# Group means of two weight matrices by rounded high and low parts on TensorE

## The diff under test

W_v's chunks 0 to 3 keep the 32-bit product. For chunks 4 to 11 (W_k and W_q) ScalarE also writes the magnitudes rounded to fp32r, VectorE subtracts these from the unrounded ones into a low part, and TensorE makes two fp32r products that add up in the same bank. GpSimd makes an fp32r copy of the matrix of equal entries once. The mean of chunk 3 stays behind the first quarter of the first value products, those of chunks 4 to 11 each move one place back in TensorE's order: chunk 11 now stands behind the first key product.

```diff
--- before.py
+++ after.py
@@ -72,6 +72,8 @@
 BESIDE = {(kind, b, i): n for kind, b, n in (("v", 2, 4), ("k", 2, 4), ("k", 3, 2)) for i in range(4)}
 BESIDE["v", 3, 1] = 8
 
+MEAN_BEHIND = {("v", 1, 0): 7, ("v", 1, 1): 8, ("v", 1, 2): 9, ("v", 1, 3): 10, ("k", 0, 0): 11}
+
 RAW = {TURN["k", b, i]: (b - 2) * G + i for b in (2, 3) for i in range(G)}
 FIRST_RAW = min(RAW)
 assert sorted(RAW) == list(range(FIRST_RAW, len(ROTATED)))
@@ -141,6 +143,7 @@
         k_lo = sb("k_lo", [P, G, BLK], F32R)
         run_max = sb("run_max", [P, G, HG, TQ], F32)
         hidden_t = sb("hidden_t", [P, STRIP], F32)
+        mean_of_r = sb("mean_of_r", [P, P], F32R)
 
 
 
@@ -154,6 +157,7 @@
         xq_hi, xq_lo = xq[:, 0], xq[:, 1]
         x_second = rope_t[:].rearrange("p a s t -> p (a s) t")
         w_parts = [(wv_hi, wv_lo), (wk_hi, wk_lo), (wq_hi, wq_lo)]
+        abs_hi, abs_lo = k_hi[:, 0:G, :], k_lo
 
         ident_zeroed, rows_zeroed, head_rows_set = sem("ident_zeroed"), sem("rows_zeroed"), sem("head_rows_set")
         q_hi_stored, q_lo_stored = sem("q_hi_stored"), sem("q_lo_stored")
@@ -164,6 +168,7 @@
         rope_loaded, rope_own_loaded = [sem(f"rope_loaded{j}") for j in range(2)], sem("rope_own_loaded")
         abs_done, sign_done, mean_ready, signed, mask_done = (
             sem("abs_done"), sem("sign_done"), sem("mean_ready"), sem("signed"), sem("mask_done"))
+        abs_hi_done, abs_lo_done, mean_parts_set = sem("abs_hi_done"), sem("abs_lo_done"), sem("mean_parts_set")
         quant_done, w_hi_done, w_lo_done = sem("quant_done"), sem("w_hi_done"), sem("w_lo_done")
         x_hi_done, x_lo_by_dve, x_lo_by_pool = sem("x_hi_done"), sem("x_lo_by_dve"), sem("x_lo_by_pool")
         prod_ready, values_copied = sem("prod_ready"), sem("values_copied")
@@ -380,6 +385,8 @@
 
                 nc.gpsimd.memset(mean_of[:], 0.5 / QGRP).then_inc(consts, 1)
                 nc.gpsimd.memset(ones[:], 1.0).then_inc(ones_set, 1)
+                pool.wait_ge(consts, 1)
+                nc.gpsimd.tensor_copy(mean_of_r[:], mean_of[:]).then_inc(mean_parts_set, 1)
                 nc.gpsimd.memset(ident[:], 0.0).then_inc(ident_zeroed, 1)
                 pool.wait_ge(ident_zeroed, 1)
                 nc.gpsimd.affine_select(out=ident[:], in_=ident[:], compare_op=ALU.not_equal, fill=1.0, base=0,
@@ -409,11 +416,21 @@
 
             @block.tensor
             def _(pe):
-                def mean_magnitudes(n):
-                    pe.wait_ge(abs_done, n + 1)
+                def mean_of_parts(n):
+                    pe.wait_ge(mean_parts_set, 1)
+                    pe.wait_ge(abs_hi_done, n - KC + 1)
 
                     at_least(pe, signed, n - 3)
                     at_least(pe, mask_done, n - 3)
+                    to = ps[:, 4 + n % 4, :]
+                    nc.tensor.matmul(to, mean_of_r[:], abs_hi[:, n % 4, :], start=True, stop=False)
+                    pe.wait_ge(abs_lo_done, n - KC + 1)
+                    nc.tensor.matmul(to, mean_of_r[:], abs_lo[:, n % 4, :], start=False, stop=True).then_inc(mean_ready, 1)
+
+                def mean_magnitudes(n):
+                    if n >= KC:
+                        return mean_of_parts(n)
+                    pe.wait_ge(abs_done, n + 1)
                     nc.tensor.matmul(ps[:, 4 + n % 4, :], mean_of[:], w_abs[:, n % 4, :], start=True,
                                      stop=True).then_inc(mean_ready, 1)
 
@@ -524,13 +541,11 @@
                         last = part(("v", 0, t), k)
                         if k == KC - 1:
                             last.then_inc(prod_ready, 1)
-                    if k == 0:
-                        mean_magnitudes(KC - 1)
-                    mean_magnitudes(KC + k)
+                    mean_magnitudes(KC - 1 + k)
                 for product in PRODUCTS[TB:]:
                     multiply(product)
-                    if product[0:2] == ("v", 1):
-                        mean_magnitudes(2 * KC + product[2])
+                    if product in MEAN_BEHIND:
+                        mean_magnitudes(MEAN_BEHIND[product])
                 assert slot(NM + G - 1) == 2 * S3
                 turn_back(G - 1)
 
@@ -544,6 +559,11 @@
 
                     at_least(act, w_lo_done, n - 3)
                     nc.scalar.activation(w_abs[:, n % 4, :], w_raw(n), ACT.Abs, scale=2.0).then_inc(abs_done, 1)
+                    if n >= KC:
+
+                        if n >= 2 * KC:
+                            act.wait_ge(mean_ready, n - 3)
+                        nc.scalar.activation(abs_hi[:, n % 4, :], w_raw(n), ACT.Abs, scale=2.0).then_inc(abs_hi_done, 1)
                     nc.scalar.activation(w_sign[:, n % 4, :], w_raw(n), ACT.Sign).then_inc(sign_done, 1)
 
                 def high_weights(n):
@@ -667,6 +687,14 @@
 
             @block.vector
             def _(dve):
+                def low_magnitudes(n):
+                    dve.wait_ge(abs_hi_done, n - KC + 1)
+
+                    if n >= 2 * KC:
+                        dve.wait_ge(mean_ready, n - 3)
+                    nc.vector.tensor_tensor(abs_lo[:, n % 4, :], w_abs[:, n % 4, :], abs_hi[:, n % 4, :].bitcast(F32),
+                                            ALU.subtract).then_inc(abs_lo_done, 1)
+
                 def scale_and_mask(n):
 
                     dve.wait_ge(mean_ready, n + 1)
@@ -753,6 +781,8 @@
                         low_weights(n - 1)
                     if n == 1:
                         low_tokens(0, 0)
+                    if KC <= n + 1 < NW:
+                        low_magnitudes(n + 1)
                     if n == 9:
                         dve.wait_ge(hidden_loaded, 16)
                         nc.vector.tensor_scalar(mask[:], hidden_t[:].unsqueeze(1).to_broadcast([P, HG, STRIP]), LOWEST,
```

## The program it belongs to

```python
wg = w.reshape(O, g, GROUP_SIZE)                      # groups of 128 inputs
scale = jnp.clip(jnp.mean(jnp.abs(wg), axis=-1, keepdims=True), EPS)
wn = wg / scale
q = jnp.where(wn > THRESHOLD, 1.0, jnp.where(wn < -THRESHOLD, -1.0, 0.0))
return (q * scale).reshape(O, I)
...
q = split_heads(_bitlinear(x, w_q))
k = split_heads(_bitlinear(x, w_k))
v = split_heads(_bitlinear(x, w_v))
```

## Baseline

| what | before |
|---|---|
| median of 3 runs (lowest, highest) | 287.7 us (286.55, 290.13) |
| profiled execution: its time, its span | 285.89 us, 284.1 us |
| spans of the 8 cores | 280.6 to 284.1 us |
| PE busy | 270.0 us (95%) |
| DVE busy | 197.5 us (70%) |
| ACT busy | 135.4 us (48%) |
| POOL busy | 123.8 us (44%) |

### Its profile

One profiled execution on the slowest core, in us unless ns is written; L12 is line 12 of the kernel. 1 busy time (PEld: TensorE's weight loads), 2 busy tenths in 40 slices (PEclk: granted clock), 3 DMA queues, 4 the chain that ended last, 5 costly groups with the idle time before them and its releaser, 6 DMA issues. The chain is left out here.

```text
span 284.1 us, 5465 instructions; the slowest of 8 cores (280.6 to 284.1 us)
## 1 busy us (share of the span) xinstructions
PE 270.0 (95%) x2051; PEld 215.2 (76%) x2051; DVE 197.5 (70%) x313; ACT 135.4 (48%) x238; POOL 123.8 (44%) x116
## 2 busy tenths in 40 slices
PE   8899999989999999999999999999999989999990
PEld 8477677888777777778877787778777678999970
DVE  1595678969975899886554999799898656431235
ACT  1775784156625212323147667576773655333320
POOL 2327777599841537899300232050321114432214
PEclk9999999999889999999999999999999999999997
DMA  5995199978199943449999999999700000000001
GB/s 78 299 292 147 35 322 260 376 290 302 15 313 245 292 107 137 158 168 277 343 283 334 325 327 350 330 345 331 264 2 2 1 0 3 0 0 2 0 1 74
DMA packets 17578, 52.80 MB, mean 186 GB/s; under 512 B 1968, under 2 KB 2480, under 8 KB 15280
## 3 DMA queue, kind: packets, MB, share of 16 engines
q1 hardware_dynamic: 17552, 52.46, 59.0%
HBM read 33.58 MB, written 18.87 MB: 185 GB/s over the span
## 5 line engine op out<-in xcount | busy, mean ns | idle before, releaser
L728 DVE TENSOR_TENSOR pj_run_max<-ps,pj_run_max 128x896 f32<-128x896 f32 (+11 forms) x44 | 38.9, 884 | 13.1 <-PE ps L485 11.7
L1318 DVE TENSOR_TENSOR at_acc<-at_probs,at_acc 128x896 f32<-128x896 f32 (+13 forms) x56 | 45.0, 803 | 3.9
L1253 ACT ACTIVATE at_probs<-ps 128x1024 f32<-128x1024 f32 (+7 forms) x64 | 37.2, 621 | 21.4 <-PE ps L1022 19.8
L437 PE MATMUL ps<-wv_hi,xt_hi 128*128 128x512 f32 x64 | 30.4, 475 | 0.4 <-POOL xt_lo L346 0.2
L437 PE MATMUL ps<-xt_hi,wk_hi 128*128 128x512 f32 x64 | 27.6, 431 | 0.8 <-issue 0.8
L990 POOL TENSOR_TENSOR wv_lo<-v_all,wv_lo 128x256 fp32r<-128x256 f32 x15 | 14.3, 952 | 32.2 <-ACT wv_lo L1297 32.2
L365 POOL TENSOR_TENSOR pj_rotated<-pj_rotated,pj_turned 128x512 f32<-128x512 f32 (+1 forms) x20 | 24.8, 1242 | 7.6 <-DVE pj_turned L717 7.1
L590 ACT ACTIVATE pj_k_hi<-pj_rotated 128x512 fp32r<-128x512 f32 x16 | 10.1, 630 | 34.5 <-POOL pj_rotated L365 34.5
L437 PE MATMUL ps<-wv_lo,xt_hi 128*128 128x512 f32 x64 | 25.6, 399 | 0.0
L1464 DVE SCALAR_TENSOR_TENSOR v_all<-ps,s_gu,v_all 128x256 f32<-128x256 f32 x15 | 7.3, 484 | 26.3 <-PE ps L1148 24.7
L437 PE MATMUL ps<-wv_hi,xt_lo 128*128 128x512 f32 x64 | 25.5, 398 | 0.0
(11 more groups left out here) (163 smaller groups left out, 602.1 us busy)
## 6 DMA issues: line engine op xcount, KB each, us to landing
parts<-pj_k_hi SPq DMA_DIRECT2D x32, 256.0 KB, 6.0
xt_hi<-parts SPq DMA_DIRECT2D x5, 1024.0 KB, 10.3
xt_lo<-parts SPq DMA_DIRECT2D x5, 1024.0 KB, 11.6
parts<-pj_run_max SPq DMA_DIRECT2D x1, 4096.0 KB, 20.6
parts<-pj_k_lo SPq DMA_DIRECT2D x16, 256.0 KB, 5.4
v_all<-w_t SPq DMA_DIRECT2D x12, 256.0 KB, 7.8
x_raw<-x_t SPq DMA_DIRECT2D x6, 512.0 KB, 8.6
wk_lo<-parts SPq DMA_DIRECT2D x3, 1024.0 KB, 12.7
```

The lines of the kernel that those rows point to most:

```text
L437: last = nc.tensor.matmul(to, lhs, rhs, start=(k == 0 and n == 0), stop=(k == KC - 1 and n == 2))
L728: nc.vector.tensor_tensor(there, here, there, ALU.max).then_inc(max_taken, 1)
L1253: nc.scalar.activation(to, here[:, :, :, seen(e)], ACT.Exp, scale=SCALE).then_inc(exp_done, 1)
L1318: nc.vector.tensor_tensor(a, p, a, ALU.add).then_inc(added, 1)
```

## Expected

The prediction took PE, 95% busy, to bound the kernel, with DVE's new loop making PE wait: about +3 us instead of -3.3 us, a little taken off for DVE's idle time, so 287.7 + 3 = 290.7 us, range 285.5 to 294.0.

## Measured

Change in run time: +2.5%.

The kernel after takes 295.5 us (median of 4 runs, 294.11 to 296.56) beside 287.89 us for the kernel before on the same chip: ratio 1.0253, 95% interval 1.0173 to 1.0334, so about 7.3 us slower. The forecast was 290.7 us with a range to 294.0 us; the time lies above it.

The account below looks back on a forecast made before the run.

Parts of the forecast that it names:

- the price of the loop: Seven rounds, third chunk of first value tiles to second key product: about +3 us instead of -3.3 us.
- PE bounds the kernel here, so 3.3 us spared on PE lie on its path: Around the change PE is 95% busy; eight chunks each give back 0.41 us, 3.3 us in all, on PE's path.
- The new subtraction closes a loop through VectorE and PE waits in each round: Chunk n's second product needs DVE's subtraction, behind scaling n-1, which needs PE's mean n-1; PE's round would be 3.2 us.
- A round is 3.6 to 4.2 us: DVE-PE loop: scale and mask 1.2, weights' low part 1.3, subtraction 0.6 to 1.3, second product with hand-overs 0.45 us.
- +3 us over the rounds, and rotations 1 us later still: Seven rounds cost about +3 us; W_q's last chunk, behind the first key product, delays DVE's rotations some 1 us more.
- rounds of 4.2 us and rotations late giving 294 us or more: Slower case: if rounds take 4.2 us or more and rotations start late too, the kernel takes 294 us or more.
- Later stages run on PE and do not give this back: Stages after the rounds run on PE, so the time lost before them stays lost; no size given.
- The later places of the means: Priced through W_q's last chunk, now behind the first key product: DVE goes over to the rotations some 1 us later.

## Afterwards

### Why the prediction was wrong

Main cause of the measured outcome: the new subtraction on VectorE, which stands in a loop with PE and in that loop also waits for GpSimd. PE cannot finish the mean of a chunk before VectorE's subtraction for that chunk, and VectorE makes that subtraction only after scaling with PE's mean of the chunk before. The steady rounds take 4.19 us where PE's took 3.62 us; over all seven rounds from the scaling of chunk 4 to that of chunk 11 the mean on VectorE is 31.09 / 7 = 4.44 us instead of 25.25 / 7 = 3.61 us (21.01 to 46.26 us before, 23.11 to 54.20 us after). PE waits 7.8 us, the rotations of the keys start at 58.55 instead of 50.30 us, and the rest of the kernel takes the same 234 us behind that start. With subtraction and low product left out, the kernel takes 1.0043 times the time of before instead of 1.0253: these two are 6.0 us of the 7.3 us.

The step that failed is the price of the loop: the prediction put +3 us on its rounds and nothing on its entry, at chunk 4; the trace has 5.8 us and 2.1 us. The steps one by one:

- **PE bounds the kernel here, so 3.3 us spared on PE lie on its path.** Wrong. This was read from a PE that is 95% busy and shows few waits. With 5.1 us taken off PE, means at their old places, no subtraction and only the eight roundings on ScalarE left of what was added, the kernel took 1.0025 times as long as before (0.9988 to 1.0061). The trace of before had shown the reason:

```profile
44.22 1.02 PE L417 MATMUL ps<-v_all,mean_of 128*128 128x512 f32 x2
...
53.27 0.39 PE L437 MATMUL ps<-xt_hi,wk_hi 128*128 128x512 f32 x1
```

```profile
46.26 0.68 DVE L674 SCALAR_TENSOR_TENSOR pj_run_max<-ps,pj_run_max 128x512 f32<-128x512 f32 x1
...
50.90 0.68 DVE L707 TENSOR_TENSOR pj_rotated<-ps,pj_rope_t 128x512 f32<-128x512 f32 x1
```

PE began the mean of chunk 11 at 44.22 us, it takes 0.87 us, and VectorE came to it at 46.26 us: the means were ahead of their consumer. The PSUM bank that the fourth key product needs was free at 51.58 us (50.90 + 0.68, when the first rotation's multiplication by the cosine ended) and PE took it at 53.27 us, a slack of 1.7 us. More than that could not be won on PE before this bank. In the run with 5.1 us less on PE, PE took the bank at 52.60 us, 0.7 us earlier than before, since the rotations started 0.9 us later; not even the 0.7 us shows in the time.
- **The new subtraction closes a loop through VectorE and PE waits in each round.** Right: eight waits, 7.8 us. With the subtraction put ahead of the scaling, every instruction kept, PE's wait on it fell to 0.2 us and the time to 1.0172 (1.0141 to 1.0203). That interval overlaps the one of the kernel after (1.0173 to 1.0334), so what the loop through PE costs by itself, some 2.3 us, is less sure than that it was opened.
- **A round is 3.6 to 4.2 us: low part of the weights 1.3 us, new subtraction 0.6 to 1.3 us, hand-over 0.45 us.** The range held the steady round at its end, 4.19 us, but this is in part luck, as errors of the terms cancelled. The low part of the weights took 0.60 us from start to start, not 1.3: GpSimd was idle when it began. The new subtraction took 1.79 us, more than its upper value, and the hand-over 0.59 us. The 1.3 us came from the low part in the kernel before, which began 0.46 us after a GpSimd multiplication of 1.31 us and took 1.39 us:

```profile
35.63 1.31 POOL L337 TENSOR_TENSOR v_all<-v_all,pj_run_max 128x512 f32<-128x512 f32 x1 [1.90 <-DVE v_all L676]
```

The new subtraction starts 0.37 us after a GpSimd multiplication of 1.62 us. Of the 0.40 us more, 0.31 us is thus the longer multiplication, which itself begins while the low part of the weights is on VectorE (38.90 us, inside 38.67 to 39.35 us), and 0.09 us the earlier start. With its first operand in PSUM the subtraction took 0.68 us in the middle of the same GpSimd instruction, the round fell to 3.22 us and the time to 1.0105 (1.0036 to 1.0175). The waiting for GpSimd is thus about 4.2 us of the cost; this interval and that of the kernel after just touch, the traces (rotations 5.1 us earlier) leave less doubt. It is not to be added to the 2.3 us above: both runs shorten the same rounds. The Trainium skill has a rule for this, in "SBUF — State Buffer", section "Who interferes with whom": a VectorE instruction with two SBUF inputs contends with a GpSimd instruction that reads SBUF, through a lock that one of them holds at a time, and a VectorE instruction with at most one SBUF input, outside the modes that use both ports, does not. The trace agrees: the subtraction ended 0.54 us after GpSimd's multiplication did, and with one operand in PSUM it was not held up.
- **+3 us over the rounds, and rotations 1 us later still.** This is the step that put the time outside the range. The scaling of chunk 11 came 54.20 - 46.26 = 7.9 us late. Of this, 2.1 us are there at chunk 4, where PE's low product waited 1.23 us for the first subtraction, and 5.8 us come over the seven rounds. The first two of these were 5.5 and 4.7 us; VectorE and GpSimd also split x there. The later start of the rotations, by contrast, was put too high: it is 0.3 us more than the lateness of chunk 11, not 1 us. The prediction had named the outcome, rounds of 4.2 us and rotations late giving 294 us or more, but as the less likely one.
- **Later stages run on PE and do not give this back.** Right: in eight kernels, the part behind the first rotation takes 232.3 to 234.7 us on the slowest core.
- **The later places of the means.** The prediction priced them only through chunk 11. With 32-bit products they alone cost 1.012 (1.0093 to 1.0146), 3.4 us, since VectorE, which had found each mean ready, now waits for PE's 3.62 us rounds. With short products and no subtraction they cost little: 1.0043 at the new places against 1.0025 at the old, intervals overlapping. The costs of places and loop are therefore not a sum; in the kernel after it is the loop that paces. The new products at the old places took 1.048 (1.0436 to 1.0524), which rules out the places as the reason why the new products are slow.

What the runs leave open: the last 1.2 us of the cost, which ScalarE's eight roundings and the later places share. The roundings with the means at their old places measured 0.25% (0.7 us), within the noise, so neither share is shown. The low product on PE was never left out without the subtraction.

The change's own saving was real, on PE alone. The product of unrounded numbers held PE 0.87 us, a rounded one holds it 0.23 us, a ratio of 3.8. The Trainium skill, in "FP8 and Floating Point Precision", section "TensorE Precision Notes", gives four passes for true FP32; the trace agrees.

### What to carry to other kernels

An engine at 95% with no waits need not be what sets the time: compare when it hands over a result with when the consumer takes it up, here a product begun at 44.22 us and taken up at 46.26 us. What is spared ahead of a consumer that is already late becomes idle time. And before splitting a product into parts that another engine has to make, follow the dependences round once: if the part for chunk n+1 comes after the consumer of product n in that engine's order, the two engines run in lockstep, and every wait inside the ring, also one for a third engine, is paid in each round; make the part a chunk earlier, and look which operands lie in SBUF while GpSimd works. Either remedy, tried alone, took back only part of the loss: 1.0172 and 1.0105 instead of 1.0253, and no kernel tried here was faster than the one before.

### What the hardware showed that was not expected

- One VectorE instruction of 128x512 elements took 0.69 us begun with GpSimd idle and 1.79 us begun 0.37 us after a GpSimd multiplication, and 0.68 us again with one operand in PSUM, GpSimd at work all the while (1.62 us from 40.88 us on).
- In the kernel with the new products at the old places PE waited 4.05 us before 23.04 us. Behind that wait the next product started 0.59 us later, against 0.33 us behind the waits of at most 2.0 us in the kernel after (41.12 to 41.45 us), and the granted clock is 0.50 from 23 to 26 us, the lower of the two levels, 1.2 and 2.4 GHz, and back at 1.00 by 27 us. The kernel after has 0.9 or more in every slice before 160 us. What else differed between the two was not tested.
